# Attention and expert FFN on eight cores: a slot table with fillers becomes one explicit list of steps per engine

### What does this kernel compute?

```python
def gnn(x, mask, Wq, Wk, Wv, Wo, bo):          # 4 heads of 64, 512 tokens, width 256
    q, k, v = split_heads(x @ Wq), split_heads(x @ Wk), split_heads(x @ Wv)
    sim = where(mask, q @ k.T * 64 ** -0.5, -finfo.max)
    return merge_heads(softmax(sim) @ v) @ Wo + bo

def ffn(x, ...):
    normed = (x - mean(x)) / sqrt(var(x) + 1e-5) * ln_g + ln_b
    x_attn = normed @ attn_w.T + attn_b + x
    h = gelu(x_attn @ fc1_w[e].T + fc1_b[e])   # expert e, width 1024
    y = h @ fc2_w[e].T + fc2_b[e]
    return gelu(y @ next_w.T + next_b)

x = x + gnn(layernorm(x), adj, ...)
x = x + ffn(layernorm(x), ...)
```

### What does the change do?

The slot loop and its five tables give way to one list per engine, in which every step (the attention tiles' steps too: scores, mask, exp, invert, divide, turn, split) stands by itself. The operations and the engines that do them are unchanged. The sequence differs in many places. Two loads of weights get a list on SyncE. `moments`, `var_eps` and `rstd` get a slot for each batch, and three waits are written out that the order had implied (`v_high`, `hidden`, `attn_weights_high`). Among the moved steps: on ScalarE `x 0,1` stands ahead of `wqkv 0,1`; on VectorE `x 0,1` stands ahead of `stats1 1,0`; on GpSimd both `xbo` steps, the splits of fc1 and `wsq 0,2` stand later, and `wsq 0,0` earlier.

```diff
-PE_START = [('xT', 0, 0), ('xT', 0, 1), ('qk', 0, 0), ('qk', 0, 1), ('qk', 0, 2)]
-PE_STEPS = {
-    (0, 1): [('qk', 0, 3)],
...
-ACT_START = [('wqkv', 0, 0), ('x', 0, 0), ('wqkv', 0, 1), ('x', 0, 1), ('k', 0, 0), ('q', 0, 0)]
-ACT_STEPS = {
-    (0, 0): [('wqkv', 0, 2), ('k', 0, 1), ('q', 0, 1)],
-    (0, 3): [('q', 0, 2)],
...
-DVE_START = [
-    ('stats1', 0, 0), ('stats1', 0, 1), ('normx', 0, 0), ('wqkv', 0, 0), ('normx', 0, 1), ('x', 0, 0),
-    ('stats1', 1, 0), ('x', 0, 1), ('stats1', 1, 1), ('wqkv', 0, 1), ('normx', 1, 0), ('k', 0, 0),
-    ('q', 0, 0), ('wqkv', 0, 2),
...
-POOL_START = [('roots1', 0, 0), ('roots1', 0, 1)]
-POOL_STEPS = {
-    (0, 0): [('masks', 0, 0), ('roots1', 1, 0), ('roots1', 1, 1), ('xbo', 0, 0)],
-    (0, 1): [('masks', 1, 0), ('xbo', 1, 0)],
-    (2, 0): [('fc1', 0, 0)],
-    (6, 1): [('fc1', 0, 1)],
-    (10, 1): [('fc1', 0, 2)],
-    (11, 1): [('wsq', 0, 0)],
-    (14, 0): [('wsq', 0, 2)],
-    (15, 1): [('fc1', 0, 3)],
-    (18, 0): [('o', 0, 0)],
-    (21, 0): [('fc2', 0, 0)],
-    (23, 0): [('o', 0, 1)],
-    (24, 1): [('fc2', 0, 1), ('roots2', 0, 0)],
-    (25, 1): [('roots2', 0, 1)],
-    (30, 1): [('o', 1, 0)],
-    (32, 0): [('fc2', 0, 2)],
-    (33, 0): [('o', 1, 1)],
-    (36, 0): [('fc2', 0, 3)],
-    (48, 1): [('roots2', 1, 0)],
-    (49, 1): [('roots2', 1, 1)],
-}
+SP_ORDER = [
+    ('fc1', 0, 0), ('fc2', 0, 0),
 ]
+PE_ORDER = [
+    ('xT', 0, 0), ('xT', 0, 1), ('qk', 0, 0), ('qk', 0, 2), ('scores', 0, 0), ('scores', 0, 1),
+    ('qk', 0, 3), ('scores', 0, 2), ('scores', 0, 3), ('v', 0, 0), ('scores', 0, 4), ('scores', 0, 5),
+    ('turn', 0, 0), ('v', 0, 1), ('scores', 0, 6), ('scores', 0, 7), ('xT', 1, 0), ('turn', 0, 1),
+    ('turn', 0, 2), ('scores', 0, 8), ('scores', 0, 9), ('turn', 0, 3), ('xT', 1, 1), ('turn', 0, 4),
...
+    ('v', 1, 1), ('scores', 1, 11), ('turn', 1, 4), ('scores', 1, 12), ('turn', 1, 5), ('wo', 0, 0),
+    ('wo', 0, 1), ('scores', 1, 13), ('turn', 1, 6), ('turn', 1, 7), ('scores', 1, 14), ('values', 1, 0),
+    ('turn', 1, 8), ('turn', 1, 9), ('values', 1, 1), ('nT', 0, 0), ('nT', 0, 1), ('scores', 1, 15),
+    ('turn', 1, 10), ('yT', 0, 0), ('turn', 1, 11), ('yT', 0, 1), ('attn', 0, 0), ('attn', 0, 1),
+    ('turn', 1, 12), ('values', 1, 2), ('turn', 1, 13), ('fc1', 0, 0), ('fc1', 0, 1), ('turn', 1, 14),
+    ('fc1', 0, 2), ('fc1', 0, 3), ('turn', 1, 15), ('fc2', 0, 0), ('fc2b', 0, 0), ('fc1', 0, 4),
+    ('values', 1, 3), ('fc1', 0, 5), ('fc2b', 0, 1), ('fc1', 0, 6), ('fc1', 0, 7), ('fc2b', 0, 2),
+    ('wo', 1, 0), ('fc2', 0, 1), ('wo', 1, 1), ('fc2', 0, 2), ('fc2b', 0, 3), ('fc2', 0, 3),
...
+ACT_ORDER = [
+    ('x', 0, 0), ('wqkv', 0, 0), ('x', 0, 1), ('wqkv', 0, 1), ('wqkv', 0, 2), ('k', 0, 0),
+    ('q', 0, 0), ('q', 0, 1), ('q', 0, 2), ('wsq', 0, 0), ('k', 0, 1), ('q', 0, 3),
+    ('exp', 0, 0), ('k', 0, 2), ('k', 0, 3), ('exp', 0, 1), ('exp', 0, 2), ('exp', 0, 3),
+    ('split', 0, 0), ('exp', 0, 4), ('v', 0, 0), ('exp', 0, 5), ('split', 0, 1), ('wsq', 0, 2),
...
+    ('yT', 0, 1), ('split', 1, 11), ('exp', 1, 14), ('a', 0, 0), ('a', 0, 1), ('split', 1, 12),
+    ('split', 1, 13), ('o', 1, 0), ('exp', 1, 15), ('hidden', 0, 0), ('split', 1, 14), ('hidden', 0, 1),
+    ('split', 1, 15), ('second', 1, 2), ('hidden', 0, 2), ('bnext', 0, 0), ('hidden', 0, 3), ('second', 1, 3),
+    ('hidden', 0, 4), ('o', 1, 1), ('hidden', 0, 5), ('hidden', 0, 6), ('hidden', 0, 7), ('n', 1, 0),
+    ('n', 1, 1), ('yT', 1, 0), ('yT', 1, 1), ('y2', 0, 0), ('y2', 0, 1), ('a', 1, 0),
...
+DVE_ORDER = [
+    ('stats1', 0, 0), ('stats1', 0, 1), ('normx', 0, 0), ('normx', 0, 1), ('wqkv', 0, 0), ('x', 0, 0),
+    ('x', 0, 1), ('stats1', 1, 0), ('stats1', 1, 1), ('normx', 1, 0), ('wqkv', 0, 1), ('normx', 1, 1),
+    ('k', 0, 0), ('q', 0, 0), ('q', 0, 1), ('wqkv', 0, 2), ('mask', 0, 0), ('mask', 0, 1),
+    ('k', 0, 1), ('mask', 0, 2), ('invert', 0, 0), ('mask', 0, 3), ('q', 0, 2), ('k', 0, 2),
+    ('q', 0, 3), ('k', 0, 3), ('invert', 0, 1), ('mask', 0, 4), ('mask', 0, 5), ('divide', 0, 1),
...
+    ('mask', 1, 7), ('add', 0, 2), ('mask', 1, 8), ('split', 1, 0), ('split', 1, 1), ('invert', 1, 4),
+    ('mask', 1, 9), ('invert', 1, 5), ('k', 1, 3), ('add', 0, 3), ('split', 1, 2), ('mask', 1, 10),
+    ('split', 1, 3), ('v', 1, 0), ('invert', 1, 6), ('mask', 1, 11), ('split', 1, 4), ('invert', 1, 7),
+    ('mask', 1, 12), ('v', 1, 1), ('invert', 1, 8), ('residual', 0, 0), ('residual', 0, 1), ('split', 1, 5),
+    ('stats2', 0, 0), ('invert', 1, 9), ('invert', 1, 10), ('invert', 1, 11), ('stats2', 0, 1), ('split', 1, 6),
+    ('split', 1, 7), ('mask', 1, 13), ('add', 1, 0), ('normn', 0, 0), ('split', 1, 8), ('normn', 0, 1),
+    ('normy', 0, 0), ('split', 1, 9), ('normy', 0, 1), ('n', 0, 0), ('n', 0, 1), ('invert', 1, 12),
+    ('mask', 1, 14), ('add', 1, 1), ('split', 1, 10), ('split', 1, 11), ('invert', 1, 13), ('invert', 1, 14),
+    ('attended', 0, 0), ('attended', 0, 1), ('a', 0, 0), ('a', 0, 1), ('divide', 1, 14), ('split', 1, 12),
+    ('mask', 1, 15), ('split', 1, 13), ('invert', 1, 15), ('h', 0, 0), ('split', 1, 14), ('split', 1, 15),
+    ('add', 1, 2), ('h', 0, 1), ('add', 1, 3), ('h', 0, 2), ('h', 0, 3), ('h', 0, 4),
+    ('h', 0, 5), ('residual', 1, 0), ('stats2', 1, 0), ('residual', 1, 1), ('stats2', 1, 1), ('h', 0, 6),
...
+POOL_ORDER = [
+    ('roots1', 0, 0), ('roots1', 0, 1), ('masks', 0, 0), ('roots1', 1, 0), ('roots1', 1, 1), ('wsq', 0, 0),
+    ('masks', 1, 0), ('divide', 0, 0), ('divide', 0, 2), ('divide', 0, 3), ('divide', 0, 4), ('divide', 0, 5),
+    ('fc1', 0, 0), ('divide', 0, 6), ('divide', 0, 7), ('divide', 0, 8), ('fc1', 0, 1), ('divide', 0, 9),
+    ('divide', 0, 10), ('divide', 0, 11), ('divide', 0, 12), ('fc1', 0, 2), ('divide', 0, 13), ('fc1', 0, 3),
+    ('o', 0, 0), ('divide', 0, 14), ('divide', 0, 15), ('xbo', 0, 0), ('divide', 1, 0), ('divide', 1, 1),
+    ('divide', 1, 2), ('divide', 1, 4), ('divide', 1, 5), ('o', 0, 1), ('divide', 1, 6), ('fc2', 0, 0),
+    ('divide', 1, 8), ('divide', 1, 11), ('roots2', 0, 0), ('roots2', 0, 1), ('divide', 1, 12), ('fc2', 0, 1),
+    ('divide', 1, 13), ('o', 1, 0), ('fc2', 0, 2), ('divide', 1, 15), ('wsq', 0, 2), ('o', 1, 1),
+    ('xbo', 1, 0), ('fc2', 0, 3), ('roots2', 1, 0), ('roots2', 1, 1),
+]
...
-        moments = sb("moments", [P, 2, QT, 2])
-        var_eps = sb("var_eps", [P, 2, 2, QT])
-        rstd = sb("rstd", [P, 2, 2, QT])
+        moments = sb("moments", [P, 2 * BATCHES, QT, 2])
+        var_eps = sb("var_eps", [P, 2 * BATCHES, 2, QT])
+        rstd = sb("rstd", [P, 2 * BATCHES, 2, QT])
...
+            for kind, b, j in SP_ORDER:
+                steps[kind](b, j)
...
-            def fill(s, place):
-
-                for kind, b, j in PE_STEPS.get((s, place), ()):
-                    steps[kind](b, j)
-
-            for kind, b, j in PE_START:
+            for kind, b, j in PE_ORDER:
                 steps[kind](b, j)
-            for g in range(AHEAD_SCORES):
-                scores(g)
-            for s in range(SLOTS):
-                fill(s, 0)
-                if s + AHEAD_SCORES < ALL:
-                    scores(s + AHEAD_SCORES)
-                fill(s, 1)
-                if 0 <= s - LAG_TURN < ALL:
-                    prob_transposes(s - LAG_TURN)
-                fill(s, 2)
 
         @block.scalar
...
             def v_high(b, u):
                 act.wait_ge(v_ready, at(2, b, u))
+                if b > 0:
+
+                    act.wait_ge(o_ready, HEADS * b)
                 copy(v_cat[:, 2 * u:2 * u + 2, :, 0:DH],
...
@@ -849,6 +757,9 @@
                 if n >= HID_RING:
 
                     act.wait_ge(h_lo_done, n + 1 - HID_RING)
+                if n < HID_RING:
+
+                    act.wait_ge(*((wo_lo_done, 1), (wattn_lo_done, DC), (wnext_lo_done, 1))[n])
                 i = n % HID_RING
...
 
             def attn_weights_high(b, j):
 
+                act.wait_ge(wsq_in, 16)
                 act.wait_ge(cols_in, 16)
```

More of the change, by code:

```diff
@@ new lines @@
+ACT_ORDER = [
[3 more added lines that the diff above has]
+    ('split', 0, 0), ('exp', 0, 4), ('v', 0, 0), ('exp', 0, 5), ('split', 0, 1), ('wsq', 0, 2),
+    ('split', 0, 2), ('exp', 0, 6), ('exp', 0, 7), ('v', 0, 1), ('split', 0, 3), ('x', 1, 0),
+    ('split', 0, 4), ('x', 1, 1), ('exp', 0, 8), ('wattn', 0, 0), ('split', 0, 5), ('exp', 0, 9),
+    ('exp', 0, 10), ('exp', 0, 11), ('split', 0, 6), ('split', 0, 7), ('exp', 0, 12), ('second', 0, 0),
+    ('q', 1, 0), ('q', 1, 1), ('k', 1, 0), ('exp', 0, 13), ('split', 0, 8), ('exp', 0, 14),
+    ('split', 0, 9), ('k', 1, 1), ('second', 0, 1), ('q', 1, 2), ('exp', 0, 15), ('split', 0, 10),
+    ('exp', 1, 0), ('o', 0, 0), ('split', 0, 11), ('exp', 1, 1), ('q', 1, 3), ('split', 0, 12),
+    ('k', 1, 2), ('split', 0, 13), ('exp', 1, 2), ('exp', 1, 3), ('split', 0, 14), ('split', 0, 15),
+    ('second', 0, 2), ('k', 1, 3), ('split', 1, 0), ('exp', 1, 4), ('split', 1, 1), ('divide', 1, 3),
```

(101 more changed lines are left out.)

213 lines of the change are left out of this document (46 added, 167 removed), and 24 rows, old and new, of tables (DVE_ORDER, DVE_STEPS, PE_ORDER, PE_STEPS).

### What did one profiled run look like?

One profiled execution on the slowest core, in us unless ns is written; L12 is line 12 of the kernel. 1 busy time (PEld: TensorE's weight loads), 2 busy tenths in 40 slices (PEclk: granted clock), 3 DMA queues, 4 the chain that ended last, 5 costly groups with the idle time before them and its releaser, 6 DMA issues.

```text
span 161.0 us, 2362 instructions; the slowest of 8 cores (158.7 to 161.0 us)
## 1 busy us (share of the span) xinstructions
PE 144.4 (90%) x752; PEld 114.6 (71%) x752; DVE 115.5 (72%) x272; ACT 107.5 (67%) x210; POOL 71.1 (44%) x87
## 2 busy tenths in 40 slices
PE   6563987999999977999976899999999999999992
PEld 2153855878886755789865678888988898888891
DVE  5665879999899998999999994542977582542043
ACT  3112869999799999999677779837217447963132
POOL 2525859779796679465363456004470000000000
PEclk9985589999999999999999999999999999999999
DMA  3999033000000044000000000000000001000003
GB/s 112 243 196 252 13 113 150 4 2 2 0 0 4 0 113 149 0 0 4 0 0 0 0 0 4 0 2 0 0 6 0 0 32 65 0 4 33 0 0 130
DMA packets 6510, 6.58 MB, mean 41 GB/s; under 512 B 481, under 2 KB 6242, under 8 KB 6498
## 3 DMA queue, kind: packets, MB, share of 16 engines
q1 hardware_dynamic: 6498, 6.43, 13.9%
HBM read 5.38 MB, written 1.05 MB: 40 GB/s over the span
## 4 chain that ended last, share of the span: by engine, by line
PE 51%; DVE 17%; ACT 13%; issue 7%; DMA 6%; POOL 2%; SPq 2%; DVEq 0%; POOLq 0%; ACTq 0%
PE work_ps L517 23%; PE score_ps L693 7%; PE pT_ps L693 7%; DMA w_raw<-in_w_qkv 6%; DVE probs L1003 5%; ACT probs L794 4%; ACT pT_hi L761 3%; ACT qk L761 3%; PE pT_ps L637 3%; PE work_ps L710 2%; DVE pT_lo L915 2%; PE o_ps L652 2%; PE o_ps L651 2%; DVE wqkv_split L915 2%; DVE normed L942 2%
## 5 line engine op out<-in xcount | busy, mean ns | idle before, releaser
L1167 POOL TENSOR_TENSOR probs<-probs,inv_total 128x512 f32<-128x512 f32 x26 | 27.0, 1043 | 12.3 <-DVE inv_total L1010 12.3
L794 ACT ACTIVATE probs<-probs,shift 128x512 f32<-128x512 f32 x32 | 22.9, 715 | 1.4 <-DVE shift L1003 1.3
L915 DVE TENSOR_TENSOR pT_lo<-pT_ps,pT_hi 128x512 fp32r<-128x512 f32 x32 | 21.9, 683 | 2.6 <-ACT pT_hi L761 2.5
L637 PE MATMUL pT_ps<-ident,probs 128*128 128x128 f32 x128 | 19.6, 275 | 4.5 <-DVE pT_lo L915 3.4
L637 PEld LDWEIGHTS pT_ps<-ident,probs 128*128 128x128 f32 x128 | 14.9, 140 | 11.2 <-issue 4.6
L1003 DVE CUSTOM_DVE_ANT_0 probs<-score_ps,mask 128x512 f32<-128x512 f32 x32 | 21.6, 678 | 1.4 <-PE score_ps L627 1.1
L915 DVE TENSOR_TENSOR wqkv_split<-hid,qk 128x512 fp32r<-128x512 f32 x16 | 12.2, 765 | 13.9 <-ACT qk L761 13.9
L761 ACT ACTIVATE pT_hi<-pT_ps 128x512 fp32r<-128x512 f32 x32 | 18.9, 592 | 3.1 <-PE pT_ps L637 2.8
L517 PE MATMUL work_ps<-xT_hi,wqkv_split 128*128 128x512 f32 (+1 forms) x40 | 14.3, 428 | 2.7 <-DVE xT_lo L915 2.7
L853 ACT ACTIVATE hid<-work_ps,cols 128x512 f32<-128x512 f32 x16 | 10.9, 684 | 8.2 <-PE work_ps L517 7.9
L626 PE MATMUL score_ps<-qk 128*128 128x512 f32 x32 | 14.6, 457 | 1.9 <-DVE shift L1003 0.9
(11 more groups left out here) (117 smaller groups left out, 355.5 us busy)
## 6 DMA issues: line engine op xcount, KB each, us to landing
w_raw<-in_w_fc SPq DMA_DIRECT2D x2, 1024.0 KB, 5.9
x_rows<-in_x SPq DMA_DIRECT2D x4, 256.0 KB, 6.3
w_raw<-in_w_qkv SPq DMA_DIRECT2D x3, 256.0 KB, 9.3
hid<-in_w_sq SPq DMA_DIRECT2D x1, 768.0 KB, 8.2
adj_words<-in_adj SPq DMA_DIRECT2D x2, 256.0 KB, 7.1
out<-mask SPq DMA_DIRECT2D x4, 128.0 KB, 1.7
out<-n_rows SPq DMA_DIRECT2D x4, 128.0 KB, 1.8
bo_rows<-in_b_o SPq DMA_DIRECT2D x1, 128.0 KB, 7.6
```

The lines of the kernel that those rows point to most:

```text
L637: last = nc.tensor.transpose(ps[:, c * P:(c + 1) * P], probs[:, g % RING, c * P:(c + 1) * P], ident[:])
L794: A(probs[:, i, :], probs[:, i, :], ACT.Exp, bias=shift[:, i:i + 1], scale=-1.0, accum_out=total[:, i:i + 1]).then_inc(exp_done, 1)
L915: V.tensor_tensor(dst, src, f32(hi), ALU.subtract).then_inc(done, 1)
L1167: G.tensor_tensor(probs[:, i, :], probs[:, i, :], inv_total[:, i:i + 1].broadcast_to([P, TOKENS]), ALU.mult).then_inc(probs_done["pool"], 1)
```

### What were the times without the change?

| | before |
|---|---|
| median of 3 runs | 161.81 us |
| the profiled execution, slowest core's device time | 162.72 us |
| its span in the trace | 161.0 us (158.7 to 161.0 over the cores) |
| TensorE busy | 144.4 us, 90% |
| VectorE busy | 115.5 us, 72% |
| ScalarE busy | 107.5 us, 67% |
| GpSimd busy | 71.1 us, 44% |

### Did it help?

New time over old: 0.955, so faster.

| | before | after |
|---|---|---|
| median | 161.70 us (4 runs) | 155.02 us (4 runs, 153.69 to 156.33) |
| ratio after to before | | 0.955, 95% interval 0.9507 to 0.9592 |
| span of the profiled run, slowest core | 161.0 us | 152.0 us |
| spans of all cores | 158.7 to 161.0 us | 151.0 to 152.0 us |

The kernel is 4.5% faster; of 161.7 us that is 7.3 us (161.7 x 0.045). One run of each kernel was disturbed: it is among the medians of the table and left out of the ratio (without it the medians are 161.6 and 154.4 us).

What follows compares the result with a forecast made beforehand. Loads bound the kernel to about 20 us, VectorE and ScalarE to about 90 us, then TensorE. Terms 2.4 (low half of xT) + 0.7 (clock) + 0.5 (middle) = 3.6 us: 161.8 to 158.2 us, range 154.8 to 161.8 us.

Steps and rivals of the forecast that it cites:

- the middle of the sum: Attention middle: TensorE waited 3.4 us for pT_lo and 3.2 us for the second layer norm; lists near the old; 0.5 us.
- nearly full up to 90 us: From about 20 to 90 us VectorE and ScalarE at 9.88 and 9.92 of 10 us; the change leaves their work as is.
- The start: Up to about 20 us, bound by loads and the order behind them: 2.4 us for xT, 0.7 us for the clock.
- the low half of xT: At the start TensorE stood still 2.45 us for it; the new lists put it earlier, 2.4 us off the path.
- the clock: From 10 to 20 us, at 0.54 of the clock: unbroken work brings the full clock back sooner, 0.7 us.
- GpSimd's additions of b_o to x (xbo): Two steps no longer before the first divide: eases the first tiles, removes no VectorE or ScalarE work; no time counted.
- The strongest way to the other side: Middle: too-early steps stall engines, late next-layer weights hold up the third hidden tile; 165.3 us; slower by over 2% 0.09.
- The tail: Dense part from about 90 us, TensorE full at 10.00 of 10 us: follows what precedes it, no gain counted.

Runs made afterwards that it cites:

- both halves: New order up to about 50 us, old order from there: ratio 1.0001 to the kernel before; the complement, old order first, new from there: 0.9943.

### Why the time came out below the forecast

The main cause of the measured 7.3 us (4.5% of 161.7 us) is that the new order of steps no longer keeps TensorE waiting in the second half of the attention stretch, above all around the first batch's second layer norm. Time lost is here the time from start to start of TensorE's matmuls less their usual distances. Between the transposes of tile 15 and the first batch's product with attn_w (the attention product) TensorE lost 6.3 us before and 1.9 us after (2.6 + 3.7 against 0.9 + 1.0). The booked share shows a part of it: in the kernel before it was 9.05 of 10 us from 60 to 70 us, 9.97 from 70 to 80 and 7.26 from 80 to 90. Two runs bear on it: with the old order up to tile 7 and the new order from there, the kernel took 157.09 us, 2.4% under the kernel before; and with the steps around the first batch's second layer norm alone put back in the old sequence, the changed kernel took 158.17 us, 2.45% or 4.0 us more. A third bounds it: the same steps' new sequence alone, put into the kernel before, gave 160.90 us, 0.2% less, as the stretch up to the attention product lost 2.2 us instead of 3.7 but the stretches on both sides 0.7 us more each. So this order pays together with the new order around it, not alone; and which of the steps around the norm weighs most stays open.

Point by point:

- The forecast was 158.2 us, in a range that held the measured 155.02 us; the direction was right, the gain of 7.3 us is just over twice the 3.6 us that was summed.
- The step that failed is the middle of the sum, a term far too small. It said that TensorE waited 3.4 us for pT_lo and 3.2 us for the layer norm, that the lists were near the old ones there, and counted 0.5 us. (The 3.2 us were misplaced too: their line is that of the transposes of x, so they belong to the first layer norm, at the start.) From tile 8 to the attention product TensorE lost 8.6 us before and 3.2 us after (2.3 + 2.6 + 3.7 against 1.3 + 0.9 + 1.0): 5.4 us.
- Two readings lay behind it. The waits view lists only what lies beyond a matmul's booked end; a matmul of 512 columns is booked 0.39 us and the next can start after 0.23 us, so the view, and the busy shares, understate the stops. Even so the 7.26 of 10 us from 80 to 90 us was there to be read, and the forecast quoted 30 to 40 us alone for this stage. And the lists are near each other only by the tile at which a step stands. VectorE's old list has eight operations of the norm, 2 masks and 2 inverts among the low parts of pT (transposed probabilities) of tiles 24 and 25, GpSimd's has the roots (the norm's reciprocal square roots) ahead of a divide. The new lists move these two low parts 3 and 5 steps ahead, the last two masks 6 and 13 steps back and the last exponential 8 steps back; all of the moves around the norm together were worth 4.0 us.
- That VectorE and ScalarE are nearly full up to 90 us was right for VectorE (9.1 to 9.9 of 10 us from 30 us on) and for ScalarE only up to 70 us (8.42 and 7.49 of 10 us in the two windows behind), and the inference from it, that the change could gain there only little, was not. They are full in part with steps that the first attention product does not need at once. VectorE's operations between the first exponential and the attention product sum to 74.9 us before and 70.1 us after (summed durations, means of the cores; two norm operations, a mask, a low part of pT, two of q and k, and the next layer's bias fewer). ScalarE's were 70.8 and 67.7 us. Part of what was put off came back: from tile 31's transposes to the first batch's last layer the changed kernel needs 27.4 us, the kernel before 25.2 us.
- The start came near in size, in part by luck. It was priced at 2.4 us for the low half of xT and 0.7 us for the clock. The stop of 2.45 us went, as forecast; but it was that of core 7, where the median of the cores had 1.4 us, and TensorE now waits longer ahead of the first half's products, so that in the median the first scores come 0.9 us earlier. Ahead of tile 8 TensorE loses 2.5 us less in all, and most of it lies between the first scores and the first transposes (0.6 us lost for 3.2), for which the forecast counted nothing. With the half put back behind the weight part and the second batch's rows, the changed kernel took 155.97 us, 1.3% or 2.1 us more (1.5 us by the time lost). Start and first tiles together are 3.4 us, the difference between the kernel with the old order up to tile 7 and the changed kernel. The price of the clock was not measured apart: in the profiled runs the cores were at the lower level, 1.2 GHz, for 3.4 to 10.2 us before and for 0 to 6.8 us after, in the first 24 us.
- GpSimd's additions of b_o to x (xbo), which no longer precede the first divide: the forecast counted nothing for them. TensorE reached the first transposes 4.1 us earlier (23.4 against 27.5 us, median of the cores; 24.7 us with GpSimd's old list alone put back), but those of tile 8 only 2.0 us earlier, and with GpSimd's old list the changed kernel took 155.57 us, 0.8% more with overlapping intervals.
- The strongest way to the other side, the third hidden tile held up by the new wait for the next-layer weights, did not come: on core 3 the low part of these weights was done at 93.64 us and the third hidden tile started at 94.25 us, right behind ScalarE's step before it. It was a near thing, by 0.6 us.
- The tail followed the head, as forecast, less the 0.7 us more that TensorE loses behind the attention product. Most of that is a stop of 0.6 us ahead of the transposes of the second batch's second layer norm. On core 3 VectorE waits 2.3 us there for the second xbo step, which the new list puts late; but with GpSimd's old list that wait is gone and 0.5 us of the stop stays, so the step is not the main reason.

Two theories formed on the way fell. That the new lists build up a stock of masked tiles (up to 9 ahead of the low parts, for 7 before) and spend it in the norm: with the distance capped at 7 the kernel took 154.70 us, ratio 0.9605 against 0.955, within overlapping intervals, so the stock is worth at most a small part. That the two low parts of pT woven into the norm steps are what saves the 4.0 us: with these two alone put back it took 154.90 us, ratio 0.9562.

### What carries over to other kernels?

Count a pipelined engine's lost time from the starts of its instructions against their usual distance, stretch by stretch; here 26.7 us were lost before in the median of the cores, 28 to 29 us on core 7, part of it at half clock, where the waits view of core 7 names 12.9 us in all. Take the windows of a whole stage and not one of them: the one from 80 to 90 us held the stops that the one from 30 to 40 us did not. In a stretch where the helpers are full, ask which of their steps the next product needs, and try the rest (last masks, weight splits, biases) behind it; the same operations in another order were worth 4.5%. When two schedules are spliced to find where a gain lies, cut where TensorE has done the same steps in both: a cut where it had not cost 2.6 and 2.9 us (3.9 against 1.3, 5.2 against 2.3) and made both halves look worthless, one where it had showed no such loss.

### What did the runs show of the hardware that was not expected?

The lower clock level cost little, and how little is not shown apart. In the profiled run of the kernel before, 10.2 us at 1.2 GHz on cores 0 and 7 went with spans of 160.7 and 161.0 us, 3.4 us on cores 1 and 3 with 158.9 us: about 2 us for 7 us more at half clock, and core 4 with 6.8 us ended at 158.7 us. Cores 0 and 7 also stood longest for the low half of xT (2.6 and 2.5 us), but core 3 stood 2.1 us for it and still ended at 158.9 us. On core 7 this work was on the chain that ended last: 18 products from 15.05 us took 5.49 us.

VectorE's low part of the third weight part took 1.01 to 2.14 us on the eight cores before, beside GpSimd's addition with two inputs in SBUF, and 0.69 us on all eight once that addition was moved behind the first batch's divides. GpSimd's low part of the square weights now runs beside that part of VectorE, starting 0.3 us behind it in the median; VectorE's kept its 0.69 us, and GpSimd's took 1.42 to 1.59 us. Over both such operations it took 1285 ns before and 1652 ns after (means over the cores).
